# TensorE loops over single heads; plus and minus sums in separate banks, each half of a tile pair behind its own mask

## The chip, the cores and the metric

The kernel runs on one core of one Trainium2 chip. The metric is device time in microseconds, the median of several runs. Five engines work side by side, each with its own instruction queue, and meet in semaphores: TensorE (PE in the rows; PEld is its weight load, PEldq its sequencer), VectorE (DVE), ScalarE (ACT), GpSimd (POOL) and SyncE (SP), which here only issues DMAs.

## The reference

One graph-attention layer behind a normalisation, on 8192 nodes with 256 channels, 4 heads of 64:

```python
h = jnp.maximum(_layernorm(x, axis=-1), 0.0)
h = (h @ W).reshape(n, HEADS, OUT_DIM)
scores = leaky_relu(e_src[:, None, :] + e_dst[None, :, :], 0.2)
scores = jnp.where((adj > 0)[:, :, None], scores, -jnp.inf)
alpha = jax.nn.softmax(scores, axis=1)
out = x + jnp.einsum('ijh,jhd->ihd', alpha, h).reshape(n, HEADS * OUT_DIM)
```

`adj` is an 8192 x 8192 matrix of int32. A score depends on a row only through `e_src` and on a column only through `e_dst`, apart from the bend of the leaky ReLU. So the exponential is a product of a row's factor and a column's factor on either side of the bend, and the sum over columns is two matrix products with masks of zeros and powers of two: the "plus" mask marks the edges whose score is positive, the "minus" mask the others.

## The kernel before, in words

**First stage** (to about 279 us): the nodes are normalised, projected and scaled, and the right-hand sides of the products ("pack": high and low half of `h` in 16 bits, with a column for the denominator, 130 columns) are written to DRAM for every head.

**Main stage.** The rows are cut into 8 blocks (`ib`) of 1024 (IT = 8 groups of 128). For a block the 4 heads are gone through (`g` counts block and head), and for a head the columns, in 32 tile pairs of 256, 4 passes (`tb`) of BT = 8 pairs (`tt`). In the first seven blocks (`prep`) the next block's adjacency is loaded, converted and transposed alongside. For each tile pair:

- SP's queue refills a weight slot (`wslot`, 4 slots of two pairs each) by DMA from `pack` when PE has done its two pairs (L266), and loads adjacency (L217); it works in order.
- ACT compares the row scores with the column's threshold (L410), one call for each of the two tiles; for three pairs of eight DVE does the second (L624). ACT may be eight pairs ahead of PE, if the weight slot with the threshold has arrived.
- DVE makes the plus mask from compare, pattern and adjacency (L639) and from it the minus mask by a shift (L647). The order is written out by hand: plus of an even pair, plus of the next, minus of the even, minus of the odd, then one conversion (L492) or store of a transpose (L498), then a compare (L624).
- PE waits for `masks_rdy`, which the minus mask raises, and runs 32 matmuls (L807): 8 row groups, plus and minus, two tiles. The mask is the stationary side, the pack the moving side. Of the 16 sums (row group and sign, `i = 2 r + m`) three lie in a PSUM bank, so banks 0 to 4 hold three sums of mixed sign and bank 5 one. After the pairs 1 and 5 of a pass in a `prep` block come 8 transposes (L742).

**Head boundary.** After the last pair, PE raises `bank_done` bank by bank. ACT copies the banks out (`sums_out`, L428) after its third compare step of the next head. PE's first pair of the next head waits for each bank's copy and starts it anew with a matmul of zeros (L800). DVE adds, scales and divides in six steps (`epilogue`, L687 to L709), spread over the pairs 4 to 7 of the first pass.

**Loops.** All engines use `heads`: a loop over pairs of heads (L196), the two heads written out one after the other in its body, each as a first pass and an inner loop over the three other passes (L201). The loop over blocks is L189; the last block, without `prep`, is written out behind it. Waits go through `hold`, a semaphore wait and an increment (L180, L181).

Of the kernel before, what the change touches and what calls it, by code (L numbers as in the profile page):

```python
# [17 lines left out]
def gat_kernel(nc: bass.Bass, x: bass.AP, adj: bass.AP, W: bass.AP, att: bass.AP, out: bass.AP):  # L18
    f32, f16, bf16 = mybir.dt.float32, mybir.dt.float16, mybir.dt.bfloat16
    f8, u8, u16, u32, i32 = (mybir.dt.float8e5, mybir.dt.uint8, mybir.dt.uint16, mybir.dt.uint32,  # L20
                             mybir.dt.int32)
# [47 lines left out]
    with ctx:  # L69
# [57 lines left out]
        acc = ctx.enter_context(nc.psum_tensor("acc", [P, 6, 512], f32))  # L127
        tp = ctx.enter_context(nc.psum_tensor("tp", [P, 2, F], bf16))

        def group(k):  # L130

            return acc[:, k // 3, (k % 3) * GP:(k % 3) * GP + GW]

# [42 lines left out]
        def hold(eng, s, v):  # L178

            eng.wait_ge(s, v)  # L180
            eng.sem_inc(gate, 1)  # L181
# [166 lines left out]
        @block.scalar  # L348
        def _(act):
            act.wait_ge(nmax_rdy, 1)  # L350
            act.activation(wnorm, wn2, ACT.Sqrt, scale=float(C)).then_inc(nsq_rdy, 1)
            act.wait_ge(var_rdy, 1)
            act.activation(std, var, ACT.Sqrt).then_inc(std_rdy, 1)
            act.wait_ge(rstd_rdy, 1)

            def normalise(r, b):

                hold(act, hT_ps, r + 1)
                act.activation(hn[:, b, :], hsb[:, r, :], ACT.Relu, bias=nmr[:, bass.ds(r, 1)],  # L359
                               scale=rstd[:, bass.ds(r, 1)]).then_inc(hn_rdy, 1)  # L360

            def store_h(r, b):

                hold(act, h_ps, r + 3)
                act.activation(hsb[:, r, :], acc[:, 2 + b, 0:C], ACT.Copy).then_inc(h_rdy, 1)  # L365
                act.activation(sd[:, :, r], acc[:, 2 + b, C:WE], ACT.Copy).then_inc(sd_rdy, 1)

            for b in range(2):
                normalise(b, b)
            with act.Fori(0, NT - 1) as t:  # L370
                for b in range(2):
                    normalise(t * 2 + (2 + b), b)
                    store_h(t * 2 + b, b)
            for b in range(2):
                store_h(NR - 2 + b, b)
            act.wait_ge(nD_rdy, 2)
            for h in range(H):
                act.activation(vv[:, 0, h, :], sd[:, H + h, :], ACT.Exp, bias=negd[:, h:h + 1]).then_inc(v_rdy, 1)
                act.activation(vv[:, 1, h, :], sd[:, H + h, :], ACT.Exp, bias=neg2d[:, h:h + 1],
                               scale=LEAK).then_inc(v_rdy, 1)  # L380
            act.wait_ge(ex_rdy, 2)
            cf = coef[:, 1:, :, :].rearrange("p g r m -> p (g r m)")
            act.activation(cf, cf, ACT.Exp).then_inc(coef_rdy, 1)
            with act.Fori(0, H * NCH // NPB) as c4:
                for s in range(NPB):
                    act.wait_ge(pk_st[s], c4 * 16 + 16)
                    act.wait_ge(x32_rdy, c4 * NPB + (s + 1))
                    act.wait_ge(den_rdy, c4 * NPB + (s + 1))
                    for m in range(2):
                        hi = packs[s][:, :, 0:XB].bitcast(f16).rearrange(  # L390
                            "p k (r m g) -> p k r m g", m=2, g=GP)[:, :, :, m, 0:G1]
                        act.activation(hi, x32[:, s % 2, m, :, :].rearrange("p (k r) g -> p k r g", k=2),
                                       ACT.Copy).then_inc(hi_rdy, 1)

            def body(ib, prep):
                def at_head(g, odd):
                    hold(act, s_ld[odd], (g // 2) * 16 + 16)

                def at_body(odd, g, tb, first):
                    n = g * NB + tb  # L400
                    for tt in range(BT):
                        s, k = tt // SLOTT, tt % SLOTT
                        kd = wslot[:, s, XB:PKB].bitcast(f32)
                        if k == 0:
                            hold(act, w_slot[s], n * 16 + 16)
                        hold(act, steps, n * BT + (tt + 1))
                        cm = plus[:, tt % NC, :].rearrange("p (f b) -> p f b", b=2)
                        for b in range(2):
                            if b == 0 or tt not in DVE_CMP:
                                ins = act.activation(cm[:, :, b].bitcast(mybir.dt.int8), srep[:, odd, :],  # L410
                                                     ACT.Identity, bias=kd[:, 2 * k + b:2 * k + b + 1],
                                                     scale=HUGE)
                        ins.then_inc(cmp_act, 1)
                        if first and tt == 2:
                            sums_out(g)

                heads(act, ib, at_head, at_body)

            def sums_out(g):

                act.wait_ge(num_rdy, g + 1)
                for k in range(6):
                    if k < 5:
                        act.wait_ge(bank_done, g * (5 * NB) + (k + 1))
                    else:
                        act.wait_ge(steps, g * NT + NC)
                    m = min(3, 2 * IT - 3 * k)
                    act.activation(accs[:, 3 * k:3 * k + m, :],  # L428
                                   acc[:, k, 0:m * GP].rearrange("p (a g) -> p a g", a=m)[:, :, 0:GW],
                                   ACT.Copy).then_inc(out_rdy, 1)  # L430

            act.wait_ge(zero_done, 1)
            blocks(act, body)
            sums_out(NI * H)


        @block.vector
        def _(dve):
# [239 lines left out]

                heads(dve, ib, at_head, at_body)

            pm = accs[:, :, 0:G1].rearrange("p (r m) g -> p r m g", m=2)

            def epilogue(g, odd, step):

# [3 lines left out]
                                      ALU.add).then_inc(added, 1)  # L688
                if step == 1:
                    dve.wait_ge(added, g + 1)  # L690
                    dve.tensor_tensor(accs[:, :, 0:G1], accs[:, :, 0:G1],  # L691
                                      coef[:, g, :, :].rearrange("p r m -> p (r m)").unsqueeze(2)
                                      .broadcast_to([P, 2 * IT, G1]), ALU.mult).then_inc(scaled, 1)
                if step == 2:
                    dve.wait_ge(scaled, g + 1)
                    dve.tensor_tensor(pm[:, :, 0, :], pm[:, :, 0, :], pm[:, :, 1, :], ALU.add).then_inc(joined, 1)  # L696
# [23 lines left out]
        def _(pe):  # L720
# [54 lines left out]
                ins = pe.transpose(acc[0:NR, 4, h * P:(h + 1) * P], sd[:, h, :], ident[:, :])  # L775
            ins.then_inc(sT_ps, 1)
            pe.wait_ge(sT_rdy, 1)
            for i in range(2 * IT):
                ins = pe.matmul(group(i), identb[:, :], oneb[:, :], start=(i % 3 == 0), stop=False,
                                skip_group_check=True)  # L780
                if i % 3 == 2:
                    ins.then_inc(bank_done, 1)
            ins.then_inc(zero_done, 1)

            def body(ib, prep):
                def at_body(odd, g, tb, first):
                    n = g * NB + tb
                    for tt in range(BT):
                        s, k = tt // SLOTT, tt % SLOTT
                        masks = plus[:, tt % NC, :], minus[:, tt % NM, :]  # L790
                        hold(pe, masks_rdy, n * BT + (tt + 1))
                        if k == 0:
                            hold(pe, w_slot[s], n * 16 + 16)
                        wts = wslot[:, s, 0:XB].bitcast(f16).rearrange("p (r m g) -> p r m g", m=2, g=GP)
                        for bank in range(6):
                            if first and tt == 0:


                                hold(pe, out_rdy, g * 6 + (bank + 1))
                                pe.matmul(acc[:, bank, 0:1], zerob[:, 0:P], zerob[:, 0:1], start=True,  # L800
                                          stop=False, skip_group_check=True)
                            for b in range(2):
                                for i in range(3 * bank, min(3 * bank + 3, 2 * IT)):
                                    m = i % 2
                                    mk = masks[m].rearrange("p (f b) -> p f b", b=2)
                                    rows = mk[:, (i // 2) * P:(i // 2 + 1) * P, b].bitcast(f8)
                                    ins = pe.matmul(group(i), rows, wts[:, 2 * k + b, m, 0:GW], start=False,  # L807
                                                    stop=False, skip_group_check=True)
                            if tt == BT - 1 and bank < 5:
                                ins.then_inc(bank_done, 1)  # L810
                        ins.then_inc(steps, 1)
                        if prep and tt % 4 == 1:
                            transpose_adj(n + NT // 2, tt // 4)

                heads(pe, ib, lambda g, odd: None, at_body)

            blocks(pe, body)

# [18 lines left out]
```

## Time and profile before

| | us |
|---|---|
| median of 3 runs | 2391.85 (2390.43 to 2394.43) |
| the profiled execution | 2392.47 |
| its span, first to last instruction | 2390.9 |
| PE busy | 2105.7 (88%) |
| DVE busy | 2052.8 (86%) |
| ACT busy | 1923.9 (80%) |
| mean granted TensorE clock over the span | 0.958 of full speed |

Busy time of PE counts matmuls with modelled ends, about 0.22 us for each, though in a stream the next one starts much earlier. A row of the timeline has in brackets how long its engine stood idle ahead of it and what the profile takes to have ended that; such a releaser is inferred from semaphore events. Instructions of a queue's sequencer (branches, semaphore events) are not busy time, and show only where a line is asked for.

### The profile page before, as it was taken

The numbers are of one execution on the slowest core, as the hardware profiler recorded it, in microseconds if no ns is written. First come the engines' busy times: TensorE is split into PE (matmuls) and PEld (weight loads), VectorE is DVE, ScalarE is ACT, GpSimd is POOL, SyncE is SP. The second block draws the span as 40 slices with busy tenths as digits, with TensorE's granted clock in tenths as the row PEclk, the third lists the DMA queues.
The fourth block names the chain that finished last, engine by engine and source line by source line (L and its number), as shares of the span: only waits on it lengthen the run. The fifth ranks groups of instructions, "written<-read, shape, count | busy, mean of one in ns | idle before, by whom it ended". The sixth has DMA issues, their size and how long they took to land.

```text
span 2390.9 us, 96402 instructions
## 1 busy us (share of the span) xinstructions
PE 2105.7 (88%) x35416; PEld 2073.0 (87%) x35416; DVE 2052.8 (86%) x3451; ACT 1923.9 (80%) x2131; POOL 185.5 (8%) x175
## 2 busy tenths in 40 slices
PE   2760399999999999999999999989999999999998
PEld 1540399999999999999999999989999999999997
DVE  6679798998899898888989898998989898887776
ACT  1544588888888898887978888898888888889896
POOL 0002100000001000010001000000000000000000
PEclk9995699999999999999999999999999999999999
DMA  6865676676766666666666666666666666663332
GB/s 236 281 204 200 225 227 203 205 224 198 222 216 209 206 216 210 217 205 203 219 201 215 207 211 213 218 213 207 214 208 219 203 220 200 217 195 95 91 99 76
DMA packets 371383, 481.15 MB, mean 201 GB/s; under 512 B 19712, under 2 KB 284416, under 8 KB 371200
## 3 DMA queue, kind: packets, MB, share of 16 engines
q1 hardware_dynamic: 365056, 461.46, 60.6%
q0 software_dynamic: 6144, 16.79, 2.7%
q8 instruction: 171, 2.80, 0.5%
q14 instruction: 12, 0.10, 0.0%
HBM read 451.50 MB, written 26.67 MB: 200 GB/s over the span
## 4 chain that ended last, share of the span: by engine, by line
PE 64%; issue 11%; ACT 9%; DVE 9%; DMA 5%; DVEq 1%; ACTq 1%; SPq 0%; POOL 0%; POOLq 0%
PE acc L807 58%; ACT plus L410 7%; DMA wslot<-pack 5%; PE tp L742 4%; DVE nat L492 2%; ACT accs L428 2%; PE acc L762 1%; DVE minus L647 1%; DVE accs L691 1%; DVE accs L687 1%; PE acc L749 1%; DVE plus L639 1%; DVE accs L696 1%; DVE plus L624 1%; DVEq L588 0%
## 5 line engine op out<-in xcount | busy, mean ns | idle before, releaser
L410 ACT ACTIVATE plus<-srep,wslot 128x1024 int8<-128x1024 f32 x1664 | 1754.9, 1142 | 291.6 <-DMA wslot<-pack 253.2
L807 PE MATMUL acc<-wslot,plus 128*128 128x130 f16 x16384 | 1910.1, 222 | 38.5 <-DVE minus L647 37.3
L807 PE MATMUL acc<-wslot,minus 128*128 128x130 f16 x16384 | 1926.0, 222 | 0.1
L807 PEld LDWEIGHTS acc<-wslot,plus 128*128 128x128 fp8e5 x16384 | 1491.6, 99 | 45.0 <-issue 44.6
L807 PEld LDWEIGHTS acc<-wslot,minus 128*128 128x128 fp8e5 x16384 | 1490.5, 99 | 0.0
L639 DVE SCALAR_TENSOR_TENSOR plus<-plus,wslot,adjT 128x512 uint32<-128x512 uint32 x1024 | 738.3, 746 | 221.6 <-ACT plus L410 213.0
L647 DVE TENSOR_SCALAR minus<-plus 128x512 uint32<-128x512 uint32 x1024 | 390.6, 420 | 36.0 <-PE acc L807 36.0
L492 DVE TENSOR_SCALAR nat<-raw 128x2048 uint8<-128x2048 int32 x256 | 313.2, 1224 | 1.3 <-DMA raw<-in_adj_dram 1.3
L624 DVE TENSOR_SCALAR plus<-srep,wslot 128x1024 uint8<-128x1024 f32 x384 | 295.1, 769 | 0.0
L323 POOL DMA_DIRECT2D out_dram<-osb x64 | 88.8, 1392 | 1800.5 <-DVE osb L709 951.9
L742 PE MATMUL tp<-identb,nat 128*128 128x128 bf16 x2048 | 156.8, 220 | 26.9 <-DVE nat L492 26.9
L800 PE MATMUL acc<-zerob 128*128 128x1 bf16 x192 | 34.4, 179 | 165.5 <-ACT accs L428 112.5
L498 DVE TENSOR_SCALAR adjT<-tp 128x1024 uint16 (+1 forms) x256 | 176.4, 689 | 2.0 <-PE tp L742 0.9
L800 PEld LDWEIGHTS acc<-zerob 128*128 128x128 bf16 x192 | 21.7, 113 | 168.7 <-issue 168.6
L742 PEld LDWEIGHTS tp<-identb,nat 128*128 128x128 bf16 x2048 | 124.5, 98 | 40.1 <-issue 37.7
L319 POOL DMA_DIRECT2D osb<-in_x_dram x64 | 73.5, 1153 | 165.1 <-issue 81.7
L428 ACT ACTIVATE accs<-acc 128x390 f32<-128x390 f32 x198 | 71.6, 454 | 6.6 <-PE acc L807 6.6
L762 PE MATMUL acc<-minus,plus 128*128 128x264 f32 x256 | 68.8, 392 | 0.2 <-DVE plus L506 0.2
L365 ACT ACTIVATE adjT<-acc 128x256 f32 (+1 forms) x64 | 23.9, 373 | 51.3 <-PE acc L762 51.3
L506 DVE COPY plus<-acc 128x256 f32<-128x256 f32 x64 | 27.2, 425 | 37.9 <-PE acc L749 37.7
L749 PE MATMUL acc<-ident,plus 128*128 128x128 f32 x128 | 25.3, 282 | 27.0 <-ACT plus L359 27.0
L762 PEld LDWEIGHTS acc<-minus,plus 128*128 128x128 f32 x256 | 44.4, 194 | 4.9 <-issue 0.6
(88 smaller groups left out, 420.4 us busy)
## 6 DMA issues: line engine op xcount, KB each, us to landing
raw<-in_adj_dram SPq DMA_DIRECT2D x516, 512.0 KB, 4.8
wslot<-pack SPq DMA_DIRECT2D x516, 277.0 KB, 3.1
srep<-srow SPq DMA_DIRECT2D x33, 512.0 KB, 5.1
pack<-wslot SPq DMA_DIRECT2D x16, 554.0 KB, 3.1
pack<-raw SPq DMA_DIRECT2D x16, 554.0 KB, 3.4
adjT<-in_x_dram SPq DMA_DIRECT2D x4, 2048.0 KB, 17.5
osb<-in_x_dram POOLq DMA_DIRECT2D x64, 128.0 KB, 4.7
out_dram<-osb POOLq DMA_DIRECT2D x64, 128.0 KB, 4.5
```

The costliest lines, as they stand in the source:

```text
L319: pool.dma_start(osb[:, buf, b::2, :], rows_of(x_t, g, b)).then_inc(x_in, 16)
L323: pool.dma_start(rows_of(out_t, g, b), osb[:, buf, b::2, :]).then_inc(o_st, 16)
L410: ins = act.activation(cm[:, :, b].bitcast(mybir.dt.int8), srep[:, odd, :], ACT.Identity, bias=kd[:, 2 * k + b:2 * k + b + 1], scale=HUGE)
L428: act.activation(accs[:, 3 * k:3 * k + m, :], acc[:, k, 0:m * GP].rearrange("p (a g) -> p a g", a=m)[:, :, 0:GW], ACT.Copy).then_inc(out_r ...
L492: dve.tensor_scalar(nat[:, s, :, :], raw[:, s, :, :], 0.0, float(0x7C), ALU.is_gt, ALU.mult).then_inc(nat_rdy, 1)
L498: dve.tensor_scalar(adjT[:, (m2 // (NT // 2)) % 2, (m2 % (NT // 2)) * 2 + s, :].bitcast(u16), tp[:, s, :].bitcast(u16), 1, None, ALU.logic ...
L624: dve.tensor_scalar(plus[:, tt % NC, :].rearrange("p (f b) -> p f b", b=2)[:, :, 1], srep[:, odd, :], wslot[:, s, XB:PKB].bitcast(f32)[:, ...
L639: dve.scalar_tensor_tensor(out=masked, in0=masked, scalar=wslot[:, s, XB:PKB].bitcast(u32)[:, j:j + 1], in1=adjT[:, ib % 2, tb * BT + tt, ...
L647: dve.tensor_scalar(minus[:, tt % NM, :].bitcast(u32), plus[:, tt % NC, :].bitcast(u32), 1, TWOS, ALU.logical_shift_right, ALU.bitwise_and ...
L742: ins = pe.transpose(tp[:, s, i * P:(i + 1) * P], nat[:, s, i, :].bitcast(bf16), identb[:, :])
L762: ins = pe.matmul(acc[:, 2 + b, 0:WE], hnT[:, b, k * P:(k + 1) * P], wext[:, k, :], start=(k == 0), stop=(k == KC - 1))
L807: ins = pe.matmul(group(i), rows, wts[:, 2 * k + b, m, 0:GW], start=False, stop=False, skip_group_check=True)
```

## The change

PE alone gets other loops: one head per round, instead of two written out one after the other. The other engines keep `heads`. The sums are laid out anew: the 8 plus sums lie in banks 0 to 2 and the 8 minus sums in banks 3 to 5, in each case 3, 3 and 2 row groups. PE waits for the plus mask ahead of bank 0 and for the minus mask ahead of bank 3. The copies out and the epilogue follow the new order of the sums, all plus ahead of all minus.

```diff
-        def group(k):
+        def group(m, r):
-            return acc[:, k // 3, (k % 3) * GP:(k % 3) * GP + GW]
+            return acc[:, 3 * m + r // 3, (r % 3) * GP:(r % 3) * GP + GW]
+        def rows_in(bank):
+            return range(3 * (bank % 3), min(3 * (bank % 3) + 3, IT))
...
-                    m = min(3, 2 * IT - 3 * k)
-                    act.activation(accs[:, 3 * k:3 * k + m, :],
+                    first_row = IT * (k // 3) + rows_in(k)[0]
+                    m = len(rows_in(k))
+                    act.activation(accs[:, first_row:first_row + m, :],
...
-            pm = accs[:, :, 0:G1].rearrange("p (r m) g -> p r m g", m=2)
+            pm = accs[:, :, 0:G1].rearrange("p (m r) g -> p r m g", m=2)
...
-                    dve.tensor_tensor(accs[:, :, 0:G1], accs[:, :, 0:G1],
-                                      coef[:, g, :, :].rearrange("p r m -> p (r m)").unsqueeze(2)
-                                      .broadcast_to([P, 2 * IT, G1]), ALU.mult).then_inc(scaled, 1)
+                    mp = accs[:, :, 0:G1].rearrange("p (m r) g -> p m r g", m=2)
+                    dve.tensor_tensor(mp, mp, coef[:, g, :, :].rearrange("p r m -> p m r").unsqueeze(3)
+                                      .broadcast_to([P, 2, IT, G1]), ALU.mult).then_inc(scaled, 1)
...
-                        hold(pe, masks_rdy, n * BT + (tt + 1))
+                        hold(pe, plus_rdy, n * BT + (tt + 1))
...
                         for bank in range(6):
+                            if bank == 3:
+                                hold(pe, masks_rdy, n * BT + (tt + 1))
...
-                                for i in range(3 * bank, min(3 * bank + 3, 2 * IT)):
-                                    m = i % 2
+                                for i in rows_in(bank):
+                                    m = bank // 3
...
-                heads(pe, ib, lambda g, odd: None, at_body)
+                with pe.Fori(0, H) as h:
+                    g = ib * H + h
+                    at_body(0, g, 0, True)
+                    with pe.Fori(1, NB) as tb:
+                        at_body(0, g, tb, False)
```

## Rows read from the trace of the kernel before

**Rows 1.** Busy us by engine (instructions), clock, DMA share, GB/s; main stage with transposes.

```profile
core 0: us, PE busy (x) PEld busy (x) DVE busy (x) ACT busy (x) POOL busy (x), PEclk, DMA share, GB/s
...
300.00:2140.00 1840.00, 1754.26 (x30316) 1745.65 (x30314) 1644.49 (x2715) 1573.09 (x1608) 142.50 (x108) 0.98 0.68 212
```

**Rows 2.** Chain of waits, 1382 to 1412 us: start, length, what.

```profile
1382.49 0.45 PE tp L742 x8
1382.93 7.25 PE acc L807 x128
```

**Rows 3.** Waits of PE: engine and line, releaser, total us, times, longest.

```profile
PE acc L800 <- DVE minus L647: 42.6, 11, 4.4
PE acc L807 <- DVE minus L647: 37.3, 29, 2.1
...
PE acc L800 <- issue: 10.3, 3, 3.5
```

**Rows 4.** Timeline at a boundary between head pairs; start, us, engine, line, [idle before].

```profile
539.64 0.76 DVE L647 TENSOR_SCALAR minus<-plus 128x512 uint32<-128x512 uint32 x2
...
540.83 2.17 ACT L428 ACTIVATE accs<-acc 128x390 f32<-128x390 f32 x6
...
545.38 0.16 PE L800 MATMUL acc<-zerob 128*128 128x1 bf16 x1 [4.15 <-DVE minus L647]
```

**Rows 5.** Lines L201, L196, L189, PE's branches: ns minimum/median/maximum, first and last start.

```profile
L201 PEldq COMPARE_BRANCH  x96: 76/208/237, 311.9 to 2379.4; - x96
...
L196 PEldq COMPARE_BRANCH  x16: 76/1726/3800, 409.5 to 2379.6; - x16
...
L189 PEldq COMPARE_BRANCH  x7: 67/3390/3897, 540.6 to 2138.8; - x7
```

**Rows 6.** DMA packets, MB, share: whole span; 540.9:606; 577:609.5 (two lines); 2139:2257.

```profile
q8 instruction: 171, 2.80, 0.5%
...
q8 instruction: 6, 0.10, 0.6%
...
DMA packets 5797, 7.01 MB, mean 216 GB/s; under 512 B 290, under 2 KB 4645, under 8 KB 5797
...
q1 hardware_dynamic: 5797, 7.01, 68.5%
...
q8 instruction: 8, 0.13, 0.4%
```

**Rows 7.** Timeline, boundary inside a head pair (1408 us); first and last like wait.

```profile
1408.71 2.17 ACT L428 ACTIVATE accs<-acc 128x390 f32<-128x390 f32 x6
...
1420.85 0.74 DVE L639 SCALAR_TENSOR_TENSOR plus<-plus,wslot,adjT 128x512 uint32<-128x512 uint32 x1
...
1422.90 0.38 DVE L647 TENSOR_SCALAR minus<-plus 128x512 uint32<-128x512 uint32 x1
...
1423.58 0.22 PE L807 MATMUL acc<-wslot,plus 128*128 128x130 f16 x1 [2.00 <-DVE minus L647]
...
358.22 0.22 PE L807 MATMUL acc<-wslot,plus 128*128 128x130 f16 x1 [1.96 <-DVE minus L647]
...
2088.49 0.22 PE L807 MATMUL acc<-wslot,plus 128*128 128x130 f16 x1 [1.97 <-DVE minus L647]
```

**Rows 8.** As rows 1: behind a slow boundary, behind a 2 us wait, around a shorter one.

```profile
543.80:550.50 6.70, 5.12 (x53) 5.16 (x54) 4.53 (x8) 6.46 (x7) 0.00 (x0) 0.50 0.83 228
1424.40:1427.80 3.40, 3.40 (x35) 3.40 (x33) 3.40 (x7) 3.40 (x4) 1.36 (x1) 0.50 0.05 13
974.00:984.00 10.00, 8.52 (x151) 8.37 (x149) 9.44 (x16) 10.00 (x11) 0.00 (x0) 1.00 0.50 162
```

**Rows 9.** Holds of PE; groups by line and shape (busy us, mean ns); line L588.

```profile
L181 PEldq EVENT_SEMAPHORE  x1728: 51/51/51, 277.8 to 2377.5; - x192
...
L428 ACT ACTIVATE accs<-acc 128x390 f32<-128x390 f32 x165 | 66.1, 486 | 6.6 <-PE acc L807 6.6
...
L428 ACT ACTIVATE accs<-acc 128x130 f32<-128x130 f32 x33 | 9.7, 294 | 0.0
...
L588 DVE TENSOR_TENSOR plus<-adjT,accs x32: 1212/1226/1240, 177.3 to 261.3; 128x1024 f32 x32
```

More of the change, by code:

```diff
@@ L777, in _ @@
             pe.wait_ge(sT_rdy, 1)
[L778 to L781, printed above, removed]
+            for bank in range(6):
+                for r in rows_in(bank):
+                    ins = pe.matmul(group(bank // 3, r), identb[:, :], oneb[:, :], start=(r % 3 == 0), stop=False,
+                                    skip_group_check=True)
+                if bank < 5:
                     ins.then_inc(bank_done, 1)
@@ L802, in at_body @@
                             for b in range(2):
-                                for i in range(3 * bank, min(3 * bank + 3, 2 * IT)):
-                                    m = i % 2
+                                for i in rows_in(bank):
+                                    m = bank // 3
                                     mk = masks[m].rearrange("p (f b) -> p f b", b=2)
-                                    rows = mk[:, (i // 2) * P:(i // 2 + 1) * P, b].bitcast(f8)
-                                    ins = pe.matmul(group(i), rows, wts[:, 2 * k + b, m, 0:GW], start=False,
+                                    rows = mk[:, i * P:(i + 1) * P, b].bitcast(f8)
+                                    ins = pe.matmul(group(m, i), rows, wts[:, 2 * k + b, m, 0:GW], start=False,
                                                     stop=False, skip_group_check=True)
```

## The prediction

> **What bounds the kernel now.** I read the busy time by stretch first. Between 300 and 2140 us, where seven of the eight blocks of rows run, TensorE (PE) is busy 1754 of 1840 us, VectorE (DVE) 1644, ScalarE (ACT) 1573, and the granted clock is 0.98 [rows 1]. The reader is to see that PE is the bound, but not all the time, and that 2% of the clock is missing. Next the chain of waits: where it runs through PE, 128 matmuls take 7.25 us, 56.6 ns each, and 8 transposes 0.45 us [rows 2]. One pass of the loop body (8 tile pairs, 256 matmuls, 16 transposes) is thus 15.4 us, a head of four passes 61.6 us, without any wait. The 28 heads of these seven blocks take, from 279 to 2140 us, 66.5 us each; the other 4.9 us are what the change can touch.
>
> Then PE's waits. At L800, the first instruction of a head, they come to 42.6 + 10.3 us in 11 + 3 = 14 times, 3.8 us each; at L807, the matmuls inside a head, to 37.3 us in 29 times [rows 3]. The view blames the minus mask at L800. The timeline contradicts it: the first two minus masks of that head were written from 539.64 on, the sums were copied out from 540.83 to 543.00, and PE still stood until 545.38 [rows 4]; the minus mask that ended at that moment is a later one. What ended late is PE's own jump. The rows of the loop ends show it: the branch of the inner loop (L201, 96 times) takes at most 237 ns, that of the loop over head pairs (L196) up to 3800 ns, with a median between its taken and untaken halves, and that of the loop over blocks (L189) a median of 3390 ns [rows 5]. Eight taken jumps of L196 and six of L189 are the 14 waits. So a head boundary stalls PE when it is a jump back over a pair of heads, and not when it falls through from one head of the pair to the other.
>
> **Why the jump is slow, and whether the new one is.** PE's code arrives in instruction packets, 171 of 2.80 MB in all, 16.4 KB each. From the jump at 540.9 on, the first head of a pair draws six packets; while its inner loop repeats (577 to 609.5) none arrives, all 5797 packets being those of the data queue [rows 6]. So code that has been passed is kept, and the inner loop, half of a head, finds its start again. The pair does not: even in the last block, without transposes, eight packets came between 2139 and 2257 [rows 6], one or two more lay there before, and the jump at the end was slow. What is kept lies therefore between 4 packets (the inner loop with the packet ahead of it) and 9. The new loop returns over one head, 6 packets. Of the six sizes from 4 to 9 four hold it, and the smallest would hold the inner loop with nothing to spare; I put 0.8 on a quick return like L201's.
>
> The Trainium skill (page "Runtime: NRT & Kernel Launch", section "Instruction fetch mechanics") says that only two pages of 16 KiB are kept and that a taken branch out of that window waits for a fetch. By that rule the single-head jump would stall like the pair's, which is the first rival below; the trace disagrees for the inner loop, whose half of six packets is over two and which still returns in 0.2 us. The same section gives TensorE 128 KiB, eight such blocks, by which the head would fit and the pair not, as an estimate from that page; no run here shows this size.
>
> **The change part by part.**
> 1. *The loop over single heads.* Fourteen waits go: 52.9 us [rows 3]. What is late next at these boundaries is what is late today at the other ones, where PE falls through. There ACT copies the sums out at 1408.71 and the whole chain behind is pushed: VectorE, busy without a pause, ends the plus mask of tile pair 6 at 1421.59 and the minus mask at 1423.28, and PE starts pair 6 at 1423.58 after 2.00 us idle [rows 7]. There are 14 such waits, in the second head of every pair (the first ends at 358.22, the last at 2088.49), some 26 of the 37.3 us of [rows 3]; the heads behind a slow jump have none, since the stall gave the masks a lead. That lead goes with the stall, so these 14 heads get such a wait as well.
> 2. *Half a tile pair on its own mask.* PE now needs only the plus mask to begin, and the minus mask 16 matmuls later, 0.91 us by [rows 2]. In the case of [rows 7]: PE is free at 1421.58, the plus mask seen at 1421.59 + 0.30 = 1421.89 (0.30 is what lies between the minus mask's end and PE's start there), the half done at 1422.80, the minus mask seen at 1423.58, the pair done at 1424.49 instead of 1425.39. The wait falls from 2.00 to 0.31 + 0.78 = 1.09 us and splits in two. The old 14 gain 13 us, the new 14 cost 15 us. The other 15 waits of L807 share 11 us, 0.7 us on average; most are under 0.91 and vanish: 10 us gained. The half's credit is real only if PE's earlier progress also frees buffers earlier; ACT's next compares wait for weight slots that PE frees, so I take it whole (bounds: 0 and 0.91 us for each).
> 3. *The clock.* After the slow jump the clock is at 0.50 from 543.8 to 550.5, PE busy 5.1 of 6.7 us; after the 2.00 us wait it is at 0.50 as well [rows 8]; these are the lower of the two levels, 1.2 GHz. A stretch with 1.5 us idle kept 1.00 [rows 8]. The whole loss is 0.02 x 1840 = 37 us, of which a quarter fell on idle time: 28 us. With waits of 0.3 and 0.8 us left I let 4 us of it stay: 24 us gained.
> 4. *Edits at no cost.* The second hold per tile pair is one semaphore event of 51 ns on PE's queue [rows 9], which runs ahead of the matmuls; today's hold at each pair's start leaves no gap in the 7.25 us of [rows 2]. Bounds 0 and 1024 x 51 ns = 52 us, the end without cover, reached only if the queue never gets ahead; I take 0. Nothing is queued behind the hold but the minus half itself. The copies out change from five of 390 columns and one of 130 to four of 390 and two of 260: 5 x 486 + 294 = 2724 ns before, and with 390 ns for 260 columns on the line between these two rows [rows 9] the same after. The product with the coefficients gets one more dimension; its nearest row with such an operand, L588, takes 1226 ns for 1024 elements [rows 9], and the product has 1040: I take 0, and at worst the same 1.2 us again in 32 heads, 38 us, as it lies ahead of the minus mask of pair 6. The banks hold 3, 3, 2 rows twice instead of 3 five times and 1: the same 32 matmuls.
>
> Sum: -53 - 13 + 15 - 10 - 24 = -85 us. The profiled execution took 2392.5 us (span 2390.9), 0.6 over the median of the runs, 2391.85; so 2392.5 - 85 = 2307.5, and 2307 for a median.
>
> **Rivals.**
> - *The single-head jump is slow too* (slower than before). Then every head but the last of each stage pays: 3 per block in 8 blocks and 6 block jumps, 30 instead of 14. Price 30 x 3.8 = 113 us and a clock loss of some 1.7 us each, 51; the mask waits vanish behind the stalls. Against 53 + 37 + 28 = 118 us today that is +46: 2438. It decides at 6 packets kept. For it: the pair's jump; against: the inner loop's [rows 5, 6].
> - *A wait takes the jump's place.* If VectorE and ACT can't move ahead with PE, the half tile's credit is paid back at the next wait, and all 28 heads show the full 2.0 us of [rows 7]: -53 + 14 x 2.0 and half the clock loss, -14, gives -39: 2353. For it: DVE is busy 89% and ACT 85% [rows 1]; against: neither is full, and in [rows 7] the chain starts at ACT's copies, which PE's last sums release.
>
> **How the numbers follow.** Forecast 0.64, alone 2285 to 2335 (the coefficient product at its worst price above, all waits of L807 gone below). Slow jump 0.17. A wait in its place 0.15. The remaining 0.04 are mixtures, mostly faster. The range 2272 to 2360 takes in the forecast and the second rival and leaves out the slow jump and little else. A measurement of this kernel tells about 0.2%, 5 us, from no change: faster 0.82, same 0.01, slower 0.17.
>
> **What would show it.** Right: the branch of the new head loop near 0.2 us every time, instruction packets down from 171 to a few tens, no wait of 3.8 us at L800, the granted clock of the main stage at 1.00, and in every head at pair 6 two short waits, one before the plus half and one of about 0.8 us before the minus half. Wrong: some 30 branches of 3.4 us and a packet count like today's; or one wait of 2 us per head with no part of it moved; or gaps between the plus and minus halves where the masks were ready, which would price the added hold.

## The result and the profile after

The changed kernel takes 2296.91 us (median of 4 runs, 2295.35 to 2300.77), the kernel before, run beside it, 2391.36. The ratio is 0.9605, interval [0.9589, 0.9622]: 94 us less, where 85 were forecast (2307, range 2272 to 2360). The profiled execution of after is the slowest of its four, 2300.77 us, so the two profiled executions stand 91.7 us apart; the terms below are read against that.

From the page of after: the span, PE's and VectorE's busy share, the granted clock in tenths over 40 slices, and the instruction packets.

```profile
span 2299.2 us, 97458 instructions
PE 2078.4 (90%) x35416; PEld 2040.4 (89%) x35416; DVE 2050.3 (89%) x3451; ACT 1920.0 (84%) x2131; POOL 185.9 (8%) x175
...
PEclk9995599999999999999999999999999999999999
...
q8 instruction: 10, 0.16, 0.0%
```

The packets fell from 171 to 10 [rows 6]. Next the branches of PE's new loops in after, over heads (L822) and over passes (L825), as minimum/median/maximum in ns:

```profile
L822 PEldq COMPARE_BRANCH  x32: 67/208/209, 344.2 to 2287.9; - x32
...
L825 PEldq COMPARE_BRANCH  x96: 76/208/225, 313.2 to 2287.7; - x96
```

The jump over a head takes 208 ns in every case, like the jump over a pass; before, the jump over a pair took some 3.4 to 3.9 us [rows 5]. PE's waits in after (engine and line, releaser, total us, times, longest):

```profile
PE acc L807 <- ACT accs L432: 121.9, 31, 111.0
...
PE acc L814 <- DVE minus L651: 9.8, 22, 0.5
PE acc L814 <- issue: 4.9, 29, 0.2
PE acc L814 <- DVE plus L643: 1.6, 5, 0.4
```

L807 is now the first instruction of a head, L814 the matmuls. One wait of 111.0 us is the start; without it the first row is 10.9 us in 30 heads. The 14 waits of 3.8 us are gone, and so are the waits of up to 2.1 us for the minus mask [rows 3]. The reader is also to see two rows that have no forerunner of their size: 10.9 us at the heads' starts and 4.9 us of "issue", nearly all of it where PE enters the loop over passes (the last line of the timeline below shows one).

The main stage by busy time, in the columns of [rows 1]:

```profile
300.00:2054.00 1754.00, 1727.32 (x30332) 1713.41 (x30329) 1643.08 (x2716) 1570.13 (x1607) 142.01 (x109) 1.00 0.70 221
```

The clock is at its upper level, 2.4 GHz, from end to end of this stage, and VectorE and ACT do the same work as before (1643 and 1570 us) in a stage that ends 86 us earlier. Last, the timeline at a head's start in after, the place that answers to [rows 7]: ACT's copies, VectorE's plus and minus mask of pair 6, and PE.

```profile
1673.15 2.17 ACT L432 ACTIVATE accs<-acc 128x390 f32<-128x390 f32 x6
...
1685.38 0.74 DVE L643 SCALAR_TENSOR_TENSOR plus<-plus,wslot,adjT 128x512 uint32<-128x512 uint32 x1
...
1687.43 0.38 DVE L651 TENSOR_SCALAR minus<-plus 128x512 uint32<-128x512 uint32 x1
...
1674.04 0.16 PE L807 MATMUL acc<-zerob 128*128 128x1 bf16 x1 [0.28 <-ACT accs L432]
...
1686.42 1.07 PE L814 MATMUL acc<-wslot,plus 128*128 128x130 f16 x16 [0.31 <-DVE plus L643]
1687.96 1.07 PE L814 MATMUL acc<-wslot,minus 128*128 128x130 f16 x16 [0.47 <-DVE minus L651]
...
1691.00 1.07 PE L814 MATMUL acc<-wslot,plus 128*128 128x130 f16 x16 [0.16 <-issue]
```

From ACT's copies to the end of the minus mask of pair 6 it is 14.7 us (1673.15 to 1687.81), before 14.6 (1408.71 to 1423.28). VectorE's chain is the same length; PE now uses the half of it that comes earlier, and its one wait of 2.00 us is two, of 0.31 and 0.47.

### The profile page after: what moved, and what is told of

Read it like the earlier page. It is cut to its first block, busy times and chain, and to the rows that moved or that the text cites. A ratio compares the mean times of both kernels' runs of the same rounds, so it can differ in the third digit from the quotient of the medians.

```text
span 2299.2 us, 97458 instructions
## 1 busy us (share of the span) xinstructions
PE 2078.4 (90%) x35416; PEld 2040.4 (89%) x35416; DVE 2050.3 (89%) x3451; ACT 1920.0 (84%) x2131; POOL 185.9 (8%) x175
## 4 chain that ended last, share of the span: by engine, by line
PE 67%; issue 10%; DVE 10%; ACT 7%; DMA 3%; DVEq 1%; ACTq 0%; SPq 0%; POOL 0%; POOLq 0%
PE acc L814 61%; ACT plus L413 5%; PE tp L746 4%; DMA wslot<-pack 3%; DVE nat L496 3%; ACT accs L432 1%; PE acc L766 1%; DVE accs L696 1%; DVE accs L691 1%; DVE plus L628 1%; DVE minus L651 1%; DVE accs L700 1%; PE acc L753 1%; DVE plus L643 1%; ACT wslot L395 1%
## 5 line engine op out<-in xcount | busy, mean ns | idle before, releaser
L814 PE MATMUL acc<-wslot,minus 128*128 128x130 f16 x16384 | 1098.1, 220 | 9.8 <-DVE minus L651 9.8
L814 PE MATMUL acc<-wslot,plus 128*128 128x130 f16 x16384 | 1098.8, 220 | 6.7 <-issue 4.9
L814 PEld LDWEIGHTS acc<-wslot,minus 128*128 128x128 fp8e5 x16384 | 970.3, 98 | 13.7 <-issue 13.0
L814 PEld LDWEIGHTS acc<-wslot,plus 128*128 128x128 fp8e5 x16384 | 970.1, 98 | 12.7 <-issue 12.4
L807 PE MATMUL acc<-zerob 128*128 128x1 bf16 x192 | 32.1, 167 | 122.1 <-ACT accs L432 121.9
L807 PEld LDWEIGHTS acc<-zerob 128*128 128x128 bf16 x192 | 19.0, 99 | 126.8 <-issue 126.8
L432 ACT ACTIVATE accs<-acc 128x390 f32<-128x390 f32 (+1 forms) x198 | 71.6, 453 | 6.8 <-PE acc L814 6.8
```

Source lines behind the costliest of these rows:

```text
L432: act.activation(accs[:, first_row:first_row + m, :], acc[:, k, 0:m * GP].rearrange("p (a g) -> p a g", a=m)[:, :, 0:GW], ACT.Copy).then_i ...
L814: ins = pe.matmul(group(m, i), rows, wts[:, 2 * k + b, m, 0:GW], start=False, stop=False, skip_group_check=True)
```

## The experiments

Each kernel was timed in 3 rounds, the first four on one chip and the last four on another, where the kernel before took 2396.35 and 2396.82 us; kernels of different sets are compared by their ratios to before. The change itself has 0.9605.

**The single-head loop alone.** The kernel before, with PE's loop changed:

```diff
-                heads(pe, ib, lambda g, odd: None, at_body)
+                with pe.Fori(0, H) as h:
+                    g = ib * H + h
+                    at_body(0, g, 0, True)
+                    with pe.Fori(1, NB) as tb:
+                        at_body(0, g, tb, False)
```

> The kernel before with TensorE's loop over single heads alone; banks, sums and the one wait for both masks stay as before. If the jump over one head is quick and the half-tile wait is a gain of its own: the 14 waits of 3.8 us at L800 go (-53 us), the 14 heads behind them get a 2.0 us wait at pair 6 as the others have (+28), and the clock is still lost behind some of the 28 such waits (about 5 in 14 today, some 17 us instead of 28): about 2356 us, branch of the head loop near 0.2 us, some 10 instruction packets. Rival, the jump was all and the split of the masks adds nothing: within 5 us of the changed kernel, 2297.

Measured 2340.63 us, ratio 0.9763 [0.9744, 0.9783], 56 us less than the kernel before beside it, where 36 were expected. Waits of PE:

```profile
PE acc L800 <- ACT accs L428: 121.9, 31, 111.2
PE acc L807 <- DVE minus L647: 52.4, 36, 2.1
```

The slow jumps are gone (10 packets), and the waits for the minus mask rose from 37.3 to 52.4 us, the way the theory has it, where 37 + 28 = 65 were expected; 10.7 us more lie at the heads' starts, for which the expectation had nothing. The rival fails by 38 us, by the ratios. What the expectation missed is the clock: the mean over the span is 0.970 here, 0.974 in after, 0.958 before, so only about (0.974 - 0.970) x 2344 = 9 us are lost behind the 2 us waits, while (0.974 - 0.958) x 2391 = 38 were lost before (idle time at the lower clock counted in).

**The split alone.** The changed kernel with PE back on the loop over head pairs:

```diff
-                with pe.Fori(0, H) as h:
-                    g = ib * H + h
-                    at_body(0, g, 0, True)
-                    with pe.Fori(1, NB) as tb:
-                        at_body(0, g, tb, False)
+                heads(pe, ib, lambda g, odd: None, at_body)
```

> The changed kernel with TensorE's loop over pairs of heads as before, so only the split banks and the two waits. If the split is a gain of its own: the 14 slow jumps of 3.8 us stay, the 14 waits of 2.0 us fall by 0.9 each and the short ones go (-23), and no clock is lost behind them any more (-8): about 2360 us, 171 instruction packets. Rival, the split gains nothing while the jumps stall: 2391. If the two parts were merely additive, this gain and that of the single loop alone would sum to the 94 us of the change; by the first theory some 27 us are theirs only together.

Measured 2367.59 us, ratio 0.988 [0.9861, 0.9899]: 29 us less, 31 expected. PE's waits inside and between heads, and the packets from its page:

```profile
PE acc L807 <- DVE plus L643: 41.8, 11, 4.3
...
PE acc L807 <- issue: 12.8, 3, 4.4
PE acc L814 <- DVE minus L651: 7.7, 18, 0.7
PE acc L814 <- DVE plus L643: 4.6, 13, 0.5
PE acc L814 <- issue: 3.6, 15, 1.3
```
```profile
q8 instruction: 173, 2.83, 0.5%
```

The 14 slow jumps are all there (41.8 + 12.8 us), and the waits for masks inside the heads fell from 37.3 to 12.3 us, with 3.6 us of "issue" beside them. The releaser named at L807 changed from the minus to the plus mask, though the wait is the same jump: the view names what ended last, and a branch is not among its candidates. The span and mean clock of after, of the single loop alone and of this run:

```profile
core 0: 2299.2 us, clock 0.974
...
core 0: 2344.3 us, clock 0.970
...
core 0: 2366.7 us, clock 0.960
```

So most of the clock's loss comes from the jumps: (0.974 - 0.960) x 2367 = 33 us. The two parts sum to 2.4 + 1.2 = 3.6%, the change has 3.95%; some 0.4%, 9 us, need both, not the 27 that were expected, and with the intervals of three ratios these 9 are hardly clear of nothing.

**The new banks with one wait.** The changed kernel, waiting for both masks ahead of the first bank:

```diff
-                        hold(pe, plus_rdy, n * BT + (tt + 1))
+                        hold(pe, masks_rdy, n * BT + (tt + 1))
...
-                            if bank == 3:
-                                hold(pe, masks_rdy, n * BT + (tt + 1))
```

> The changed kernel with one wait for both masks ahead of the first bank; the sums stay in their new banks. If the new layout costs and gains nothing by itself, this is the single loop alone: 2356 us, with a 2.0 us wait at pair 6 in every head. Rival, the layout (three matmuls in a row from one mask, banks of 3, 3 and 2) carries part of the gain: clearly faster than the single loop alone, by 10 us or more.

Measured 2339.65 us, ratio 0.976 [0.9738, 0.9783], the same as the single loop alone, and so are the waits for the minus mask:

```profile
PE acc L812 <- DVE minus L651: 52.3, 39, 2.1
```

The layout is neutral; only with the earlier wait does it gain.

**A loop of three passes.** The changed kernel with another pass written out, so that the head loop spans more code:

```diff
                     at_body(0, g, 0, True)
-                    with pe.Fori(1, NB) as tb:
+                    at_body(0, g, 1, False)
+                    with pe.Fori(2, NB) as tb:
                         at_body(0, g, tb, False)
```

> The changed kernel with two passes of a head written out and a loop over the last two, so that TensorE's head loop spans three passes of code, about one and a half times the changed kernel's (some 8 to 9 packets of 16.4 KB instead of 6). If what is kept is just above a head (6 or 7 packets): the head loop's 30 jumps take 3.4 us and more again, clock and all, about 2420 us. If 8 or 9 are kept, they stay at 0.2 us: 2297 us, and the count of packets stays near 10. Rival, the size does not matter but which loops are nested: 2297 as well, then told apart by a loop of four passes.

Measured 2427.94 us, ratio 1.0123 [1.01, 1.0146]: slower than before by 1.2%, and 5% slower than the changed kernel. The head loop's branch, PE's waits at the head's start, and the packets:

```profile
L822 PEldq COMPARE_BRANCH  x32: 67/3425/3965, 344.1 to 2422.0; - x32
```
```profile
PE acc L807 <- DVE plus L643: 89.6, 24, 4.1
...
PE acc L807 <- issue: 12.6, 5, 4.4
```
```profile
q8 instruction: 257, 4.21, 0.8%
```

That is the first rival of the prediction made real, at a lower price: 32 us above the kernel before beside it, where the rival had 46. The mean clock falls to 0.940. In the seven blocks with transposes every jump back is slow, 27 with the block jumps; the first head there draws 8 packets, and each round behind a slow jump 9. In the last block, which has no transposes, the same loop draws 6 packets and jumps back three times in 0.21 us (the lowest of the four is the branch that is not taken):

```profile
L822 PEldq COMPARE_BRANCH  x4: 76/208/214, 2246.5 to 2422.0; - x4
```

Counted in the trace, with the passes of the inner loop taken once, a round of this loop is 1760 instructions of PE with transposes and 1652 without; in after it is 1183, and its first head drew 5 packets. So with the loops nested in the same way, a loop of up to 1652 instructions (6 packets) finds its start again and one of 1760 (8 packets) does not.

**Four more holds.** The changed kernel with

```diff
+                            if bank in (1, 2, 4, 5):
+                                hold(pe, plus_rdy, n * BT + (tt + 1))
```

> The changed kernel with four more holds per tile pair, ahead of banks 1, 2, 4 and 5, each on the plus mask that has long been there: five times the suspected cost of the added hold. If holds run ahead of the matmuls, as assumed: within 5 us of the changed kernel, 2297, though a head's code grows by about a tenth. If each costs its 51 ns on the path: 4096 x 51 ns = 209 us, 2506. If the head's code just outgrows what is kept (it lies somewhere between one head and one and a half): the 30 jumps of 3.4 us come back, about 2425, to be told by the branch rows.

Measured 2306.28 us, ratio 0.9622 [0.9604, 0.9641]. It is 0.17% over the change's ratio, with overlapping intervals: 4 us for 4096 holds, 1 ns each, if it is anything, and nothing like 209. The branch of the head loop stays quick, and the packets are 10:

```profile
L824 PEldq COMPARE_BRANCH  x32: 67/207/225, 345.6 to 2293.5; - x32
```
```profile
q8 instruction: 10, 0.16, 0.0%
```

A hold whose semaphore has been raised is hidden behind the matmuls where the queue is ahead of them. The trace also shows where it is not: in the first pair of each head, right behind the branch, the starts of the matmuls lie further apart at the added holds, by some 10 us in all 32 heads; part of it is made up in shorter waits at pair 6.

**The first sum in the copy's gap.** The changed kernel with the epilogue's first step moved in VectorE's order:

```diff
                         plus_mask(2 * q)
+                        if first and q == 1:
+                            epilogue(g, odd, 0)
...
-                        if first and q == 2:
-                            epilogue(g, odd, 0)
                         if q < 3:
```

> The changed kernel with VectorE's first epilogue step (the 1.2 us sum of high and low parts) moved from behind the masks of pairs 4 and 5 to between the plus masks of pairs 2 and 3, where VectorE stands idle 1.4 us in every head until ACT has copied the sums out and made its next compare. If the two waits left at pair 6 (0.3 and 0.6 us in 28 heads) come from the epilogue in VectorE's queue: both go, 25 us less, about 2272. Rival, they come from ACT's compares or the weight slots: unchanged, 2297. Worse than that if the sum, waiting for the last copy, pushes plus mask 3.

Measured 2277.61 us, ratio 0.9499 [0.948, 0.9517]: 1.1% below the change, 25 us, as the first theory has it. Its timeline at a head's start, VectorE's sum (L691) and the plus mask of pair 3 behind it, and its waits:

```profile
1657.80 1.24 DVE L691 TENSOR_TENSOR accs<-accs 128x1040 f32<-128x1040 f32 x1 [0.18 <-ACT accs L432]
1659.03 0.75 DVE L643 SCALAR_TENSOR_TENSOR plus<-plus,wslot,adjT 128x512 uint32<-128x512 uint32 x1
```
```profile
PE acc L807 <- ACT accs L432: 122.6, 32, 111.4
...
PE acc L814 <- DVE minus L651: 1.2, 2, 0.7
PE acc L814 <- issue: 0.8, 5, 0.2
```

In after, plus mask 3 stood behind an idle time of 1.40 us (timeline of VectorE):

```profile
1676.58 0.75 DVE L643 SCALAR_TENSOR_TENSOR plus<-plus,wslot,adjT 128x512 uint32<-128x512 uint32 x1 [1.40 <-ACT plus L413]
```

The sum fills it, and the waits for masks fall from 11.4 to 1.2 us. The "issue" row went from 4.9 to 0.8 us with them, so it, too, was lateness carried on. The rows fall by 14 us and the time by 25, because the view shows each idle time 0.16 us short (see the next section); counted from start to start of the matmuls, PE's idle time in the main stage falls by 22 us. What is left are 11.2 us at the heads' starts.

**Without PE's wait for the weight slot.** As the last one, with

```diff
-                        if k == 0:
-                            hold(pe, w_slot[s], n * 16 + 16)
```

> As the run before it in this set, and TensorE's own wait for the weight slot left out; the mask it waits for is made from that slot, so the order is kept through ACT and VectorE. If the 0.3 us that PE stands at L807 at each head's start are its own queue's instructions (branch, registers, three holds): one hold of some 0.15 us less at 32 heads, and as much after the waits at even pairs: 5 us less than the run before it, about 2267. Rival, that wait is ACT's copying: no difference from the run before it, within 3 us.

Measured 2275.39 us, ratio 0.949 [0.9472, 0.9508], 2 us below the last one and within its interval. The wait at the heads' starts halved in the view:

```profile
PE acc L805 <- ACT accs L432: 116.8, 16, 111.4
```

5.4 us in 15 heads instead of 11.2 in 31. In the other heads the idle time fell below what the view shows; from start to start of the matmuls, the gap there went from some 0.50 to 0.21 us. In the run before, PE's first matmul of a head mostly came 1.07 to 1.12 us behind the start of the head's branch, whenever the copies had ended; here it comes 0.83 us behind it, and 13 heads now start right behind a copy. So most of what the view puts down to ACT's copies was PE's own queue working through a new head's instructions; in the time it is too little to tell. This is the fastest kernel of the study, 5.1% below before.

**The sum moved, without the split.** The first kernel of this section with the same move in VectorE's order:

```diff
                         plus_mask(2 * q)
+                        if first and q == 1:
+                            epilogue(g, odd, 0)
...
-                        if first and q == 2:
-                            epilogue(g, odd, 0)
```

> The kernel before with the single-head loop, one wait for both masks, and the same move of the epilogue's first sum. If the split wait and this move answer the same 2.0 us at pair 6, the move alone takes 1.15 us of it in 28 heads: 32 us less than the single loop alone (2341 on the first chip), about 2309, and the split is worth some 37 us less than in the changed kernel. Rival, the wait at pair 6 has another source: 2341.

Measured 2306.58 us, ratio 0.9619 [0.9601, 0.9638], against 0.9763 for the single loop alone: 34 us less, 32 expected. The waits for the minus mask fall from 52.4 to 23.5 us:

```profile
PE acc L807 <- DVE minus L647: 23.5, 33, 1.6
```

The other half of the expectation was wrong: against the changed kernel with the same move, 0.9499, the split is still worth 29 us; without the move it is 38 (0.9763 to 0.9605). Of the 2.0 us, 0.85 is left here by the same working (0.7 on average in the 33 waits, not all of them at pair 6), about the 0.91 of half a tile pair, and the split takes most of it.

## Why the prediction was right

By its own steps, in the profiled executions:

1. *The jump*: -53 forecast. The 14 waits are gone, and every jump back over a head takes 0.21 us. The chance of 0.8 was on the right side, with room for some 40% more code: 1183 instructions are kept, 1652 as well, 1760 are not. The six packets of the working were counted behind a slow jump; the first head of after came in 5. The Trainium skill (page "Runtime: NRT & Kernel Launch", section "Instruction fetch mechanics") gives TensorE 128 KiB, eight 16 KiB blocks. Here a loop that came in 6 packets returned and one that came in 8 did not, so the trace agrees only if part of the eight is taken by code beyond the loop, which no run isolates. The same section's window of two pages does not hold for TensorE here: the loop of after came in 5 packets and returned in 0.21 us.
2. *The new waits, the old waits, the short ones*: +15 - 13 - 10. All waits of PE in the main stage, boundaries and masks together, were 52.9 + 1.3 + 37.3 + 0.2 = 91.7 us and are 10.9 + 9.8 + 4.9 + 1.6 + 0.2 = 27.4, so -64 where the sum of the terms, the jump's with them, was -61. The view counts an idle time from a matmul's modelled end, 0.22 us behind its start, while in a stream the next starts after 0.057; so it shows each one 0.16 us short, and none below that. Counted from start to start, PE's idle time in the main stage falls from 103 to 44 us, -59. Inside it two sizes were off, in opposite directions. The waits for masks are 11.4 us in the view (some 18 from start to start), and by 1.09 us in 28 heads 30 were forecast. Of the 0.78 us that were worked out ahead of the minus half, 0.47 are seen: 0.16 is the view's, and 0.15 was mis-sized, since PE starts 0.15 us behind the minus mask's end (1687.81 to 1687.96), not 0.30 as behind a mask at a pair's start. The heads' starts, for which nothing was forecast, cost 10.9 us (16), and the entry into the loop over passes 4.9 (9): a round of the loop per head is not free for PE's queue (before, where PE fell through from head to head, the starts cost 1.3 us in all), and the run without the slot's hold shows part of it. That the two errors belong together, because the masks of pair 6 hang on ACT's copies and what PE loses at the head's start it need not wait at pair 6, is argued and not shown.
3. *The clock*: -24 forecast, with 4 us left to be lost. It is 1.00 throughout the main stage, and what is left of the 91.7 us after the 64.3 of waits is 27; counted from start to start, matmuls at the lower clock cost 31 us less. So it is the 28 of the working or a little more, without the 4 that were held back. The split alone shows that most of the loss came from the slow jumps (33 us with the jumps in place, of 38), and the single loop alone that waits of 2 us cost some 9.
4. *Edits at no cost*: the second hold costs nothing that the time can tell, by the four more. The copies out of 260 columns take 388 ns (390 were worked out), and the product with its new dimension 1235 ns, as before. In after:

```profile
L432 ACT ACTIVATE accs<-acc 128x260 f32<-128x260 f32 x66 | 25.6, 388 | 0.0
...
L696 DVE TENSOR_TENSOR accs<-accs,coef 128x1040 f32<-128x1040 f32 x33 | 40.8, 1235 | 0.0
```

Of the rivals, the slow jump over a single head came with half a head more of code, in the blocks with transposes, at 32 us over before where 46 were written, with 27 slow jumps instead of 30. A wait in the jump's place did come, but as the short one that the forecast had; the credit of half a tile pair was kept, and ACT and VectorE moved with PE: they did the same work in a stage that ended 86 us earlier. That earlier freed buffers made them move is argued, and no run tests it.

The narrow range, 2285 to 2335, does not hold what it names: the product at its worst price gives 2307 + 38 = 2345, and without any of the 29 us of waits that were left it is 2278. The measured time lies inside either.

## What to carry to other kernels

Count the code that a loop's jump spans: on TensorE here a loop of 1652 instructions (6 packets) returned in 0.21 us, one of 1760 (8 packets) in 3.3 us and more, and each slow jump also cost 2 to 3 us of clock behind it. Where an engine seems to wait for a semaphore that had long been raised, ask for the branch rows of its queue before believing the releaser. And where one producer makes two inputs in turn, group the consumer's work by input and wait for each on its own; then look for an idle gap in the producer's queue that can hold what stands ahead of the later input.

## What the runs showed that was not expected

Waits of about 2 us left the clock mostly alone: in the single loop alone it fell to its lower level behind 6 of some 28 such waits, for 20 us in all, 10 us of full clock. Behind the slow jumps, with idle times of up to 4.4 us, it fell behind 13 of 14 in the split alone, for 68 us, and behind all 27 with three passes, for 174. So the price of a stall is not in proportion to its length in these runs. What decides which of the 2 us waits cost the clock stays open. And a wait of 0.3 us that the view puts down to another engine's copies sank below what the view shows in half of the heads, when an unneeded hold of the waiting engine's own queue was left out.
